# Host-side layout of the inputs of a two-layer decoder: context also transposed, weights packed by chunk and by unit

### Which function is being tuned?

```python
# x, ctx: (8, 256, 512) f32; mask: (8, 256)
x = x + xattn0(ln(x), ctx, mask)              # softmax(ln(x) ctx^T / sqrt(512)) ctx, over the masked context
h = ln(x)                                     # 512 -> 1536 -> 512, weights rounded to e4m3
x = x + (silu(h @ q(gate) * gs) * (h @ q(up) * us)) @ q(down) * ds
x = x + retention(ln(x), ctx, ctx)            # 4 heads: K, V = ctx Wh; Q = ln(x) Wh; scores summed over the batch;
                                              # group norm, times relu(ln(x) @ wg), @ wo
x = x + moe(ln(x)) + shared(ln(x))            # 8 experts, top 2 of softmax(ln(x) router^T), w1: 512 -> 2*352, w2: 352 -> 512
shared(h) = (silu(h @ sw1.T) * (h @ sw2.T)) @ sw3.T
```

### Which lines change?

The host writes the inputs in the order in which the kernel reads them. The context comes twice, as it is and transposed; the kernel loads the transposed copy straight into `ctxT`, in place of a GpSimd copy, eight TensorE transposes and a ScalarE copy per batch. The natural context of a batch is loaded one batch later, so that a batch has three loads of 512 KB in place of two. The FFN weights come packed by chunk and the experts' weights by unit, one load each in place of three, with zeros in the rows that the last hidden chunk lacks; the memset of `unit_f32` goes. The shared weights and the router come transposed, so that only the split is left of their preparation: four units of 1088 columns in steps 12 to 15 of the tile pipeline, and the router, in place of eleven smaller units in the last four steps, and the router.

```diff
         dscale = sb(ffn_w, "dscale", [P, DIM], F32)
 
 
         att0 = ExitStack()
-        ctx_stage = sb(att0, "ctx_stage", [P, ROWT, DIM], F32)
         xn0 = sb(att0, "xn0", [P, ROWT, DIM], F32)
...
 
         with ExitStack() as sw:
-            sw12_f32 = sb(sw, "sw12_f32", [P, 2, len(HC), DIM], F32)
-            sw3_f32 = sb(sw, "sw3_f32", [P, KC, HID], F32)
-            router_f32 = sb(sw, "router_f32", [EXPERTS, DIM], F32)
+            sw_f32 = sb(sw, "sw_f32", [P, KC, UNIT], F32)
+            router_f32 = sb(sw, "router_f32", [P, KC, EXPERTS], F32)
...
 
+        def loaded_inputs(b):
+            return 48 if b else 32
+
         def inside(t):
 
             return not isinstance(t, int) or 0 <= t < TILES
 
+        SW_STEP = TILES - 4
+
         def sw_units():
-
-            for t in range(2):
-                for k in range(KC):
-                    at = slice(t * HID, (t + 1) * HID)
-                    yield bank[4 + (t * KC + k) % 4][:, 0:HID], sw_split[:, k, 0, at], sw_split[:, k, 1, at]
-            for c, rows in enumerate(HC):
-                at = slice(2 * HID + c * P, 2 * HID + (c + 1) * P)
-                yield (bank[4 + (2 * KC + c) % 4][0:rows, :].rearrange("r (k n) -> r k n", n=P),
-                       sw_split[0:rows, :, 0, at], sw_split[0:rows, :, 1, at])
-            yield (bank[4 + (2 * KC + len(HC)) % 4][:, 0:KC * EXPERTS].rearrange("p (k e) -> p k e", e=EXPERTS),
-                   router_hi[:], router_lo[:])
-
+            for k in range(KC):
+                yield sw_f32[:, k, :], sw_split[:, k, 0, :], sw_split[:, k, 1, :]
+            yield router_f32[:], router_hi[:], router_lo[:]
 
         def units_of_step(t):
-            n = t - (TILES - 1)
-            return range(3 * n, min(3 * n + 3, 2 * KC + len(HC)))
+            return [t - SW_STEP] if t - SW_STEP < KC else []
 
...
@@ -354,25 +339,23 @@
             xv = x_in.rearrange("b (j p) d -> b p j d", p=P)
             cv = ctx_in.rearrange("b (j p) d -> b p j d", p=P)
             sp.dma_start(mask_u8[:], mask_in.partition_broadcast(P)).then_inc(mask_loaded, 16)
+            tv = ctxT_in.rearrange("p k (b s) -> b p k s", b=BATCH)
             for b in range(BATCH):
                 sp.dma_start(x_res[:, ROWT * b:ROWT * (b + 1), :], xv[b]).then_inc(loads[b], 16)
-                sp.dma_start(ctx_nat[:, ROWT * b:ROWT * (b + 1), :], cv[b]).then_inc(loads[b], 16)
+                sp.dma_start(ctxT[:, :, b * CTX:(b + 1) * CTX], tv[b]).then_inc(loads[b], 16)
+                if b:
+                    sp.dma_start(ctx_nat[:, ROWT * (b - 1):ROWT * b, :], cv[b - 1]).then_inc(loads[b], 16)
+            sp.dma_start(ctx_nat[:, ROWT * (BATCH - 1):ROWT * BATCH, :], cv[BATCH - 1]).then_inc(last_ctx_loaded, 16)
 
             for b in range(BATCH):
-                sp.wait_ge(loads[b], 32)
+                sp.wait_ge(loads[b], loaded_inputs(b))
                 sp.sem_inc(batches_loaded, 1)
-            sp.dma_start(gscale[:], l0_gscale.rearrange("(c p) -> p c", p=P),
-                         allow_slow_non_contiguous=True).then_inc(scales_loaded, 16)
-            sp.dma_start(uscale[:], l0_uscale.rearrange("(c p) -> p c", p=P),
-                         allow_slow_non_contiguous=True).then_inc(scales_loaded, 16)
-            sp.dma_start(dscale[:], l0_dscale.partition_broadcast(P)).then_inc(scales_loaded, 16)
+            sp.dma_start(scales[:], scales_in).then_inc(scales_loaded, 16)
+            sp.dma_start(dscale[:], dscale_in.partition_broadcast(P)).then_inc(scales_loaded, 16)
 
             def load_raw(i):
                 slot = i % RAW
-                rv = raw[:, slot, 0:2 * DIM].rearrange("p (t k f) -> p t k f", t=2, f=P)
-                sp.dma_start(rv[:, 0], gate_chunk(i)).then_inc(ring_loaded[slot], 16)
-                sp.dma_start(rv[:, 1], up_chunk(i)).then_inc(ring_loaded[slot], 16)
-                sp.dma_start(raw[:, slot, 2 * DIM:QW], l0_down[i * P:(i + 1) * P, :]).then_inc(ring_loaded[slot], 16)
+                sp.dma_start(raw[:, slot, :], ffn_in[i]).then_inc(ring_loaded[slot], 16)
             for i in range(RAW):
                 load_raw(i)
 
@@ -382,27 +365,22 @@
                 dst = split_w.rearrange("(a b) k p u -> b k p a u", b=2)[u // KC, k, :, e2]
                 sp.dma_start(dst, unit_split[:, slot].rearrange("p s u -> p (s u)")).then_inc(u_stored[slot], 16)
             for slot in range(RAW):
-                sp.wait_ge(ring_loaded[slot], 48)
+                sp.wait_ge(ring_loaded[slot], 16)
                 sp.sem_inc(batches_loaded, 1)
             for i in range(RAW, FC):
                 sp.wait_ge(w_quant, done(w_quant, i - RAW))
                 load_raw(i)
             sp.wait_ge(w_quant, done(w_quant, FC - 1))
-            sp.dma_start(wh_f32[:], wh_in.rearrange("h d e -> d h e")).then_inc(weights_loaded, 16)
+            sp.dma_start(wh_f32[:], wh_in).then_inc(weights_loaded, 16)
             sp.dma_start(wgo_f32[:, 0], wg_in.rearrange("(k p) n -> p k n", p=P)).then_inc(weights_loaded, 16)
             sp.dma_start(wgo_f32[:, 1], wo_in.rearrange("(k p) n -> p k n", p=P)).then_inc(weights_loaded, 16)
 
-            sp.wait_ge(filled, 2)
             with sp.Fori(0, EXPERTS * KC // 8) as e2:
                 for u in range(8):
                     slot, k = u % 2, u % KC
                     sp.wait_ge(u_lo, room(u_lo, e2 * 8 + u))
-                    w1e = w1_in.rearrange("(a b) (k p) f -> p b k a f", b=2, p=P)[:, u // KC, k, e2]
-                    w2e = w2_in.rearrange("(a b) i n -> b i a n", b=2)[u // KC, :, e2, k * P:(k + 1) * P]
-                    sp.dma_start(unit_f32[:, slot, 0:2 * HID], w1e).then_inc(u_loaded[slot], 16)
-                    sp.dma_start(unit_f32[:, slot, 2 * HID:2 * HID + 2 * P].rearrange("p (c n) -> p c n", n=P),
-                                 w2e[0:2 * P].rearrange("(c p) n -> p c n", p=P)).then_inc(u_loaded[slot], 16)
-                    sp.dma_start(unit_f32[0:HC[2], slot, 2 * HID + 2 * P:UNIT], w2e[2 * P:HID]).then_inc(u_loaded[slot], 16)
+                    unit = experts_in.rearrange("(a b) p k u -> b k a p u", b=2)[u // KC, k, e2]
+                    sp.dma_start(unit_f32[:, slot, :], unit).then_inc(u_loaded[slot], 16)
                     if u:
...
@@ -418,20 +396,15 @@
                              zeros[:].unsqueeze(1).broadcast_to([P, n, 2 * DIM])).then_inc(d_filled, 16)
             sp.wait_ge(c_o_ps, done(c_o_ps, 4 * HEADS - 1))
 
-            def hidden_rows(dst, src):
-                sp.dma_start(dst[:, 0:2, :], src[0:2 * P, :].rearrange("(c p) n -> p c n", p=P)).then_inc(weights_loaded, 16)
-                sp.dma_start(dst[0:HC[2], 2, :], src[2 * P:HID, :]).then_inc(weights_loaded, 16)
             sp.dma_start(router_f32[:], router_in).then_inc(weights_loaded, 16)
-            hidden_rows(sw12_f32[:, 0], sw1_in)
-            hidden_rows(sw12_f32[:, 1], sw2_in)
-            sp.dma_start(sw3_f32[:], sw3_in.rearrange("(k p) n -> p k n", p=P)).then_inc(weights_loaded, 16)
+            sp.dma_start(sw_f32[:], shared_in).then_inc(weights_loaded, 16)
 
             with sp.Fori(0, TILES) as t:
                 sp.wait_ge(row_lo, done(row_lo, t))
                 sp.dma_start(row_store[bass.ds(t * P, P), :], row_parts[:].rearrange("p s d -> p (s d)")).then_inc(row_stored, 16)
             sp.wait_ge(row_stored, 16 * TILES + 16)
             sp.dma_start(xn_all[:], row_store.rearrange("(t p) d -> p t d", p=P)).then_inc(d_filled, 16)
-            sp.wait_ge(d_sw_lo, done(d_sw_lo, 11))
+            sp.wait_ge(d_sw_lo, done(d_sw_lo, KC))
             for i in range(2):
...
@@ -501,8 +472,6 @@
             group_inverse(1, nb)
             for i in range(RAW + 4, FC):
                 quantise_last(i)
...
@@ -549,7 +518,7 @@
             for t in range(TILES - 2, TILES + 1):
                 tile_steps(t)
             pool.wait_ge(g_resid, done(g_resid, TILES - 1))
-            pool.wait_ge(d_sw_ps, 12)
+            pool.wait_ge(d_sw_lo, done(d_sw_lo, KC))
             pool.memset(lower[:], 1.0).then_inc(d_ones, 1)
...
@@ -604,17 +573,10 @@
                     for k in range(KC):
                         last = pe.transpose(pair[0][:, j, k * P:(k + 1) * P], xn0[:, j, k * P:(k + 1) * P], ident[:])
                 last.then_inc(a_xnT_psum, 1)
-                pe.wait_ge(a_ctx_staged, b + 1)
-                pe.wait_ge(a_ctxT, room(a_ctxT, b))
-                for j in range(ROWT):
-                    for k in range(KC):
-                        last = pe.transpose(pair[1][:, j, k * P:(k + 1) * P],
-                                            ctx_stage[:, j, k * P:(k + 1) * P], ident[:])
-                last.then_inc(a_ctxT_psum, 1)
 
             def score(b):
                 pe.wait_ge(a_xnT, done(a_xnT, b))
-                pe.wait_ge(a_ctxT, done(a_ctxT, b))
+                pe.wait_ge(batches_loaded, b + 1)
                 pe.wait_ge(a_masked, room(a_masked, b))
                 for j in range(ROWT):
                     for k in range(KC):
```

(129 more changed lines are left out.)

### What does the profiler show before the change?

How to read it: one execution, slowest core, us unless ns; L and a number is a source line. 1 busy time by engine, 2 the same in 40 slices (tenths; PEclk the granted TensorE clock), 3 DMA queues, 4 the chain that set the end, 5 groups by cost and what they waited for, 6 DMA issues and landing times.

```text
span 1077.2 us, 16501 instructions
## 1 busy us (share of the span) xinstructions
PE 907.7 (84%) x5073; PEld 503.6 (47%) x5074; DVE 565.0 (52%) x994; ACT 328.9 (31%) x563; POOL 189.3 (18%) x198
## 2 busy tenths in 40 slices
PE   1887868998999898899799979998899999999700
PEld 1655423444444344556355554444555566566400
DVE  3599598386776655412488866223333333333244
ACT  0332312244445344242033342111333333333200
POOL 1122143100000000000355510740000000000075
PEclk9999998999999999899899978999999999999955
DMA  8512031364555541900201036530564422222177
GB/s 295 125 53 64 7 110 31 128 201 146 190 199 184 190 158 40 389 11 0 82 30 49 39 106 257 195 147 12 207 238 172 154 78 86 70 78 85 52 227 241
DMA packets 79432, 138.01 MB, mean 128 GB/s; under 512 B 9176, under 2 KB 33752, under 8 KB 79392
## 3 DMA queue, kind: packets, MB, share of 16 engines
q1 hardware_dynamic: 71104, 107.33, 29.6%
q0 software_dynamic: 5120, 16.78, 4.7%
q10 hardware_dynamic: 3168, 13.37, 3.5%
HBM read 82.41 MB, written 55.05 MB: 128 GB/s over the span
## 4 chain that ended last, share of the span: by engine, by line
PE 35%; DMA 5%; issue 4%; DVE 4%; ACT 1%; POOL 1%; DVEq 0%; ACTq 0%; POOLq 0%
PE bank L955 7%; PE bank L937 6%; PE bank L938 6%; PE bank L887 6%; PE bank L596 3%; PE bank L898 3%; DMA xn<-sorted_y,slot_u 3%; DMA experts<-split_w 2%; PE bank L788 2%; PE bank L804 1%; POOL xn L584 1%; DVE stats L1516 1%; DVE xn L1530 1%; PE bank L869 1%; ACT w_relu L1113 0%
## 5 line engine op out<-in xcount | busy, mean ns | idle before, releaser
L676 PE MATMUL bank<-xT_hi,wq 128*128 (+1 forms) x384 | 146.4, 381 | 6.8 <-DVE xT_lo L1390 4.0
L676 PE MATMUL bank<-xT_lo,wq 128*128 (+1 forms) x384 | 146.2, 381 | 0.0
L937 PE MATMUL bank<-experts,xgT_hi 128*128 x312 | 97.1, 318 | 10.9 <-issue 9.1
L938 PE MATMUL bank<-experts,xgT_hi 128*128 x312 | 96.8, 317 | 0.0
L1702 DVE SCALAR_TENSOR_TENSOR th<-bank,tg 128x352 f32<-128x352 f32 x39 | 20.5, 525 | 133.7 <-ACT tg L1186 133.7
L697 PE MATMUL bank<-wq,fT_hi 128*128 128x512 f16 x192 | 74.6, 389 | 18.8 <-DVE fT_lo L1403 13.6
L584 POOL DMA_INDIRECT xn<-sorted_y,slot_u x32 | 33.5, 1048 | 322.3 <-DMA sorted_y<-ty 309.0
L697 PE MATMUL bank<-wq,fT_lo 128*128 128x512 f16 x192 | 74.4, 388 | 0.0
L955 PE MATMUL bank<-experts,thT_hi 128*128 x234 | 69.6, 379 | 2.9 <-DMA experts<-split_w 1.4
L676 PEld LDWEIGHTS bank<-xT_hi,wq 128*128 128x128 f16 x384 | 37.8, 98 | 53.3 <-DVE xT_lo L1390 3.9
L1398 DVE SCALAR_TENSOR_TENSOR fused<-bank,uscale,silu 128x512 f32<-128x512 f32 x48 | 35.9, 747 | 48.6 <-issue 27.2
(11 more groups left out here) (234 smaller groups left out, 1868.2 us busy)
## 6 DMA issues: line engine op xcount, KB each, us to landing
split_w<-unit_split SPq DMA_DIRECT2D x32, 544.0 KB, 3.1
experts<-split_w ACTq DMA_DIRECT2D x6, 2176.0 KB, 9.4
unit_f<-in_L_ffn_w SPq DMA_DIRECT2D x32, 352.0 KB, 3.7
sorted_x<-zeros SPq DMA_DIRECT2D x3, 3328.0 KB, 22.5
xg<-sorted_x SPq DMA_DIRECT2D x39, 256.0 KB, 2.7
sorted_y<-ty SPq DMA_DIRECT2D x39, 256.0 KB, 2.0
experts<-split_w SPq DMA_DIRECT2D x2, 2176.0 KB, 19.8
x_res<-in_x SPq DMA_DIRECT2D x8, 512.0 KB, 10.5
```

Source lines behind the costliest of these rows:

```text
L676: last = pe.matmul(bank[at][:], wq[:, c, (t * KC + k) * P:(t * KC + k + 1) * P], part[:, k, bass.ds(g * GW, GW)], start=(k == 0 and part i ...
L937: pe.matmul(bank[1][:, 0:HID], part[:, k, :], experts[:, EXPERTS - 1 - expert, at:at + HID], start=first, stop=end)
L938: last = pe.matmul(bank[2][:, 0:HID], part[:, k, :], experts[:, EXPERTS - 1 - expert, at + HID:at + 2 * HID], start=first, stop=end)
```

### What were the times without the change?

| | before |
|---|---|
| median of 3 runs | 1083.7 us |
| span of the profiled execution (no separate time is listed for it) | 1077.2 us |
| TensorE busy | 907.7 us (84%) |
| VectorE busy | 565.0 us (52%) |
| ScalarE busy | 328.9 us (31%) |
| GpSimd busy | 189.3 us (18%) |
| DMA | 79432 packets, 138.01 MB |
| mean granted TensorE clock | 0.942 |

### What was predicted before the run?

The prediction took three stages, each with another limit: +12 - 6 - 4 - 2 = 0, with other small savings of 1 or 2 us, for 1082 us, from 1072 to 1093 us.

### Did it help?

Run time went up by 0.93%.

The changed kernel takes 1094.0 us (median of 5 runs, 1091.55 to 1095.84) against 1083.7 us for the kernel before (1080.95 to 1086.74), a ratio of 1.0093 with a 95% interval of 1.0068 to 1.0119. The forecast was no change that counts, 1082 us, in a range that ended at 1093 us.

A forecast was written before the change was run, and what follows sets the result against it.

The forecast's parts named there:

- no change that counts: Whole kernel: time within 0.5% of the kernel before, chance 0.42.
- The start: Up to the end of the first attention: first count 12 us later, 6 us back, net +6 us.
- The experts' units: Beside the FFN: one load for three and no memset take a third off ScalarE's 12.8 us of waits, -4 us.
- The tile pipeline: At its end: 3.0 us of preparation mostly leave the chain, VectorE's longer splits cost about 1 us, net -2 us.
- The 3.0 us: End of the tile pipeline: the router's transpose, copy and split in the chain, 1.72 + 0.60 + 0.69 us.
- The way to the slow side: Whole kernel: start 14 us later, only 4 back, unit waits stay, 1092 us; slower by over 0.5% had chance 0.26.

### Why the prediction of no change was wrong

**The cause.** The kernel became 10.3 us slower through two matters of order: SyncE issued eight more loads before it counted the first batch, and VectorE split the shared weights ahead of the product that TensorE needed next. With the natural context's loads issued after SyncE had counted the batches, and nothing else altered, the changed kernel took 1084.1 us; with the shared weights' units split in the last four steps of the tile pipeline, and nothing else altered, 1087.75 us; with both, and so with the same bytes and the same work, 1078.55 us, against 1083.7 us before and 1094.0 us after the change.

**The start: near in the net, in part by luck.** The forecast was that SyncE, which counts the first batch only after it has pushed every load into a full queue, would do so 12 us later with eight loads more, and that 6 us would come back by the FFN, net +6. Measured were 13.9 us, 7.6 us and net +6.3 us: the mechanism is borne out, and two misses in opposite directions cancelled. The eight loads cost 10.8 us, 1.35 us each and not the 1.22 counted: with them behind the count, it came at 22.5 us in place of 33.3. The other 3.2 us, where 2.2 were allowed, stand beside the transposed loads with their 1 KB runs: 22.5 us against 19.3 with 16 loads ahead of the count in either kernel. Of what came back, VectorE's wait for the scores gave 2.6 us. A source that the forecast missed is the normalisation, which ran at 845 ns a tile beside GpSimd's copy of the context and at 544 ns without it, 4.9 us over 16 tiles; with such a copy alone put back, the FFN started 2.0 to 4.0 us later.

**The experts' units: mis-sized.** The forecast took 4 us, a third of ScalarE's waits for a unit, from one load per unit in place of three. The three waits fell from 12.8 to 11.9 us only, and the stretch from the FFN's first product to the tile pipeline gained 0.5 us. SyncE's queue and ScalarE after the change show why:

```profile
259.45 4.64 SPq L366 DMA_DIRECT2D split_w<-unit_split  x2
264.66 0.96 SPq L383 DMA_DIRECT2D unit_f<-in_experts  x2
...
269.20 1.11 ACT L984 ACTIVATE unit_split<-unit_f 128x1088 f16<-128x1088 f32 x1 [3.90 <-DMA unit_f<-in_experts]
```

SyncE's loop runs over eight units, and stores the eighth before it loads the next. ScalarE's wait of 3.90 us lies within that load's way, 264.66 to 269.20 us, and comes once every eight units; the kernel before had the same order, and its first of three loads at 258.96 us was waited for until 264.42. At the three waits that way took 5.5, 4.5 and 4.3 us before and 4.5, 4.5 and 4.7 us after: one load in place of three saved 0.9 us at the first and nothing at the others. I did not try another order.

Nor is a wait of ScalarE the kernel's time. TensorE is the busy engine here (60.6 us of the 65 from 190 to 255 us in the kernel before), and at the first two of the three waits it stood idle for VectorE's `fT_lo`, the result behind the unit's split, for 1.39 and 0.95 us before the change and for 0.32 and 0.83 us after it; around the third it waited for four `down` products of VectorE, 3.0 us before and 2.8 after. So at most 5.3 of ScalarE's 12.8 us reached TensorE before the change, and 4.0 after it. TensorE's waits for these two kinds of results from 190 to 425 us, the kernel before first (us in total, times, longest):

```profile
PE bank L697 <- DVE down L1410: 5.2, 8, 0.9
PE bank L697 <- DVE fT_lo L1403: 4.8, 4, 1.8
...
PE bank L660 <- DVE down L1351: 5.1, 8, 1.2
PE bank L660 <- DVE fT_lo L1344: 3.6, 4, 1.8
```

**The tile pipeline: wrong in sign, and the step that failed.** The forecast was -2 us: 3.0 us of preparation leave the chain before the router, and VectorE's longer splits, four units of 1088 columns in steps 12 to 15, cost about 1 us, a figure with no row behind it. The pipeline became 5.4 us longer: the place of VectorE's splits cost 6.6 us, and 1.2 us were gained beside it. VectorE does have time to spare, some 0.7 us a step, but in the middle of the step, as a wait for ScalarE, and the split was put at its end, where the next thing that VectorE does is the gate product for which TensorE waits. There it cost 0.79 us of waiting for ScalarE's half and 1.29 us of its own, and the steps took 8.2 us, the last 9.0, in place of 6.0 to 6.3. With VectorE's half moved into the middle of the following step, the same work in the same steps, they took 6.7 and 6.3 us, and the pipeline 107.1 in place of 113.7. The forecast left the order of VectorE's stream out.

The 3.0 us were misread as well. The forecast called them the router's transpose, copy and split; their lines name `sw_split`, and they are the last units of the shared weights. In the kernel before the router's own share is smaller, 0.59 us of transposes on TensorE and these two:

```profile
640.22 0.20 ACT L1150 ACTIVATE router_hi<-bank 128x32 f16<-128x32 f32 x1
...
641.01 0.11 DVE router_lo L1586
```

From the end of the last row's transposes to the router's first product the kernel before took 3.2 us and the changed one 1.6, as the last row's own steps on ScalarE and VectorE remain: a gain of 1.6 us, not 3.0. It is there when the splits stand in the middle of the steps, where the pipeline is 1.2 us shorter than before the change. With the units in the last four steps it is lost again (108.7 us against 108.3), since the router's split then stands behind the fourth unit's and TensorE waits 3.2 us for it.

**The way to the slow side.** The forecast also named a slower outcome, 1092 us: a start 14 us later, only 4 us back, and the unit waits as they were. The first and the last came, but 7.6 us came back and not 4, and its sum keeps the pipeline's -2 us. That it lands near 1094.0 us is luck.

**The normalisation beside GpSimd.** Beside GpSimd's copy of about 1040 ns the slowest normalisation took 1252 ns and the fastest 533, and without the copy none of the 16 took more than 549; with such a copy alone put back, their mean rose from 544 to 888 ns. The Trainium skill, page "SBUF — State Buffer", section "Who interferes with whom", says that VectorE and GpSimd share a pair of ports, that a `tensor_scalar` can need it, and that the one that comes second waits for the whole of the other's instruction; by that rule the one caught behind the copy pays and the other does not, and the trace agrees, with 1252 against 533 ns.

**What stays open.** The profiled runs differ by 15.1 us and the timed ones by 10.3. Every listed time is 1.7 to 1.8 us above its span, so the profiled execution of the kernel before took about 1079 us (an estimate), some 5 us under the median of its timed runs, which is the difference. In the profiles 3.9 us arise behind the router, in stages that the change leaves alone. There the changed kernel and its five variants took 434.0 and 437.5 us where the mean granted TensorE clock was 0.92 of full speed, and 439.1 to 439.9 us, the changed kernel among them, where it was 0.91; the kernel before took 436.0 us at 0.92. Time and clock go together in this stretch; what sets the clock there is not shown. Marks of equal code also wandered by 2 us at the FFN's start, at a mean granted clock of 0.95 up to there in all three, and I did not find what moves them.

### What carries over to other kernels?

A load costs what stands behind it in its issuer's stream: count how many loads a queue must take before the stream reaches the signal that others wait for, and put the ones that are needed later behind that signal. In a pipeline tuned to one engine's pace, slack has a place as well as a size; work added to another engine belongs where that engine waits already, not ahead of the product that the limiting engine needs next. A wait of an engine that is not the limit is worth only what of it reaches the one that is. And work taken off an engine that is not the limit can still pay, if it slowed its neighbour.

### What did the runs show of the hardware that I had not expected?

SyncE takes 0.4 to 0.7 us to issue a load of 512 KB while the queue has room (the first eight of the kernel before; the ninth took 2.0 us), and is then held to about the pace of the transfers: most of the later loads took 1.2 us, while the DMA moved 388 GB/s, or 512 KB in 1.35 us. How much fits ahead seems to hang on the runs of a load: when the last load had been issued, about 3.7 MB were still to come in the kernel before (331 GB/s from 19.1 to 30.4 us, all runs of 2 KB), and about 3.0 MB in the changed one (361 GB/s from 33.0 to 41.3 us, a third of the bytes in runs of 1 KB). With the natural context's eight loads of 2 KB runs issued last it was about 3.5 MB (337 GB/s from 32.2 to 42.5 us). These are estimates from the windows of the three traces; the length of the runs was not varied alone.
